# TensorE order of one tile: the kmat transpose and K times v placed behind the v products of graphs 0 and 1 of the next tile

## The diff under test

On TensorE, tile t's kmat transpose stood between the gravity chunks 1 and 2 of tile t + 1 and K times v behind chunk 3. Both now stand behind the v products of graphs 0 and 1 of tile t + 1; the v products of graphs 2 and 3 follow. The list of slots changes with it, and so the bank of most products. On ScalarE the copy of the transpose comes behind the gravity chunks, and the copies of v for graphs 0 and 1 come before the centering and wait until K times v of the same graph is done. On VectorE the low part of the transpose comes behind the gravity chunks, and the low parts of v for graphs 0 and 1 stand between the x1 rows. In the last iteration, with no v products at that place, the transpose and K times v come behind all gravity chunks.

```diff
--- before.py
+++ after.py
@@ -23,9 +23,10 @@
 
 
 SLOTS = ([("yl", 0, "cur"), ("yl", 1, "cur"), ("inv", 0, "prev"), ("yl", 2, "cur"), ("yl", 3, "cur"),
-          ("yg", 0, "cur"), ("yg", 1, "cur"), ("kT", 0, "prev"), ("yg", 2, "cur"), ("yg", 3, "cur")]
+          ("yg", 0, "cur"), ("yg", 1, "cur"), ("yg", 2, "cur"), ("yg", 3, "cur")]
+         + [("v", 0, "cur"), ("v", 1, "cur"), ("kT", 0, "prev")]
          + [("kv", g, "prev") for g in range(G)]
-         + [("v", g, "cur") for g in range(G)]
+         + [("v", 2, "cur"), ("v", 3, "cur")]
          + [("qT", 0, "prev")]
          + [("hT", k, "next") for k in range(4)]
          + [("qT", 1, "prev")]
@@ -34,8 +35,9 @@
 BANK = {(name, k): n % RING for n, (name, k, _) in enumerate(SLOTS)}
 
 
-K_STAGE = SLOTS.index(("kv", 3, "prev")) + 1
-LAST_SLOTS = (SLOTS[:K_STAGE]
+Y_STAGE = SLOTS.index(("yg", 3, "cur")) + 1
+LAST_SLOTS = (SLOTS[:Y_STAGE] + [("kT", 0, "prev")]
+              + [("kv", g, "prev") for g in range(G)]
               + [("v", 0, "cur"), ("v", 1, "cur"), ("inv", 0, "cur"), ("v", 2, "cur"), ("v", 3, "cur"),
                  ("kT", 0, "cur"), ("qT", 0, "prev"), ("qT", 1, "prev")]
               + [("kv", g, "cur") for g in range(G)]
@@ -465,7 +467,7 @@
                     mm = nc.tensor.matmul(dst[:], qT[:, g, k, :], q_rhs[:, k, :], start=(k == 0), stop=(k == C - 1))
                 mm.then_inc(ffn_done, 1)
 
-            def y_and_k(i):
+            def y_rows(i):
 
                 prev = not (isinstance(i, int) and i == 0)
                 if prev:
@@ -478,20 +480,21 @@
                 y_chunk(i, "yl", 3)
                 y_chunk(i, "yg", 0)
                 y_chunk(i, "yg", 1)
-                if prev:
-                    k_T(i, "prev")
                 y_chunk(i, "yg", 2)
                 y_chunk(i, "yg", 3)
-                if prev:
-                    k_v(i, "prev")
 
             def body(i):
                 prev = not (isinstance(i, int) and i == 0)
-                y_and_k(i)
+                y_rows(i)
                 if not prev:
                     pe.wait_ge(wvo_lo_out, C)
-                for g in range(G):
-                    v_rows(i, g)
+                v_rows(i, 0)
+                v_rows(i, 1)
+                if prev:
+                    k_T(i, "prev")
+                    k_v(i, "prev")
+                v_rows(i, 2)
+                v_rows(i, 3)
                 half_grams(i)
                 if prev:
                     q_T(i, "prev", 0)
@@ -503,7 +506,9 @@
 
             steps(pe, body)
 
-            y_and_k(LAST)
+            y_rows(LAST)
+            k_T(LAST, "prev")
+            k_v(LAST, "prev")
             half_grams(LAST)
             grams(LAST)
             v_rows(LAST, 0)
@@ -575,6 +580,8 @@
 
             def v_out(i, g):
                 act.wait_ge(v_done, G * i + g + 1)
+                if g < 2 and not (isinstance(i, int) and i in (0, LAST)):
+                    act.wait_ge(kv_done, G * (i - 1) + g + 1)
                 hi_part(v_hi[:, g, :], bank("v", g)[:]).then_inc(v_hi_out, 1)
 
             def half_gram_copy(t, half):
@@ -612,7 +619,7 @@
                     act.wait_ge(ffn_done, G * t + g + 1)
                     nc.scalar.activation(y[:, g, :], bank("ffn", g)[:], ACT.Copy, scale=q_scale_of(t)[:, g:g + 1]).then_inc(ffn_out, 1)
 
-            def y_and_k(i):
+            def y_rows_out(i):
                 prev = not (isinstance(i, int) and i == 0)
                 y_out(i, "yl", 0)
                 y_out(i, "yl", 1)
@@ -622,25 +629,24 @@
                 y_out(i, "yl", 3)
                 y_out(i, "yg", 0)
                 y_out(i, "yg", 1)
-                if prev:
-                    kT_out(i - 1)
                 y_out(i, "yg", 2)
                 y_out(i, "yg", 3)
+                if prev:
+                    kT_out(i - 1)
 
             def body(i):
                 prev = not (isinstance(i, int) and i == 0)
                 t = i - 1
-                y_and_k(i)
+                y_rows_out(i)
+                v_out(i, 0)
+                v_out(i, 1)
                 if prev:
                     center(t, 0)
-                v_out(i, 0)
-                if prev:
                     center(t, 1)
                     q_round(t, 0)
-                v_out(i, 1)
+                v_out(i, 2)
                 if prev:
                     q_round(t, 1)
-                v_out(i, 2)
                 v_out(i, 3)
                 half_gram_copy(i, 0)
                 half_gram_copy(i, 1)
@@ -653,7 +659,7 @@
 
             steps(act, body)
 
-            y_and_k(LAST)
+            y_rows_out(LAST)
             half_gram_copy(LAST, 0)
             center(LAST - 1, 0)
             half_gram_copy(LAST, 1)
@@ -845,19 +851,26 @@
                 dve.wait_ge(kT_hi_out, t + 1)
                 lo_part(kT_lo[:], bank("kT")[:], kT_hi[:]).then_inc(kT_lo_out, 1)
 
-            def x1_rows(t, half):
+            def x1_row(t, g):
+
+                if not (isinstance(t, int) and t in (0, LAST)):
+                    dve.wait_ge(y_ready, G * (t - 1) + g + 1)
+                dve.wait_ge(kv_done, G * t + g + 1)
+                nc.vector.tensor_tensor(x1_of(t)[:, g, :], bank("kv", g)[:], tile_x(t, g), ALU.add).then_inc(x1_ready, 1)
+
+            def x1_stats(t, half):
 
                 dst = x1_of(t)
-                for g in (2 * half, 2 * half + 1):
-                    if not (isinstance(t, int) and t in (0, LAST)):
-                        dve.wait_ge(y_ready, G * (t - 1) + g + 1)
-                    dve.wait_ge(kv_done, G * t + g + 1)
-                    nc.vector.tensor_tensor(dst[:, g, :], bank("kv", g)[:], tile_x(t, g), ALU.add).then_inc(x1_ready, 1)
                 dve.wait_ge(x1_ready, G * t + 2 * half + 2)
                 ln_stats(lambda g: dst[:, g, :], st2, mv2, ve2, (st2_ready, mv2_ready, ve2_ready), t, half)
                 dve.wait_ge(mv2_ready, G * t + 2 * half + 2)
                 s = slice(2 * half, 2 * half + 2)
                 nc.vector.tensor_scalar(neg_mean[:, s], mv2[:, s, 0], -1.0, None, ALU.mult).then_inc(neg_mean_ready, 1)
+
+            def x1_rows(t, half):
+                x1_row(t, 2 * half)
+                x1_row(t, 2 * half + 1)
+                x1_stats(t, half)
 
             def scales(t, half):
 
@@ -919,20 +932,22 @@
                 y_lo_chunk(i, "yg", 0)
                 y_lo_chunk(i, "yg", 1)
                 if prev:
-                    kT_lo_part(t)
                     ln1_rows(i + 1, (2, 3))
                     y_lo_chunk(i, "yg", 2)
                     y_lo_chunk(i, "yg", 3)
-                    x1_rows(t, 0)
+                    kT_lo_part(t)
+                    x1_row(t, 0)
+                    v_lo_rows(i, 0)
+                    x1_row(t, 1)
+                    v_lo_rows(i, 1)
+                    x1_stats(t, 0)
                     x1_rows(t, 1)
                     scales(t, 0)
-                    v_lo_rows(i, 0)
                     scales(t, 1)
-                    v_lo_rows(i, 1)
+                    v_lo_rows(i, 2)
                     q_rows(t, 0)
-                    v_lo_rows(i, 2)
+                    v_lo_rows(i, 3)
                     q_rows(t, 1)
-                    v_lo_rows(i, 3)
                     qT_rows(t, 0)
                 else:
                     y_lo_chunk(i, "yg", 2)
```

More of the change, by code:

```diff
@@ L480, in y_and_k, with body @@
                 y_chunk(i, "yg", 1)
+                y_chunk(i, "yg", 2)
+                y_chunk(i, "yg", 3)
+            def body(i):
+                prev = not (isinstance(i, int) and i == 0)
+                y_rows(i)
+                if not prev:
+                    pe.wait_ge(wvo_lo_out, C)
+                v_rows(i, 0)
+                v_rows(i, 1)
                 if prev:
                     k_T(i, "prev")
-                y_chunk(i, "yg", 2)
-                y_chunk(i, "yg", 3)
-                if prev:
                     k_v(i, "prev")
-            def body(i):
-                prev = not (isinstance(i, int) and i == 0)
-                y_and_k(i)
-                if not prev:
-                    pe.wait_ge(wvo_lo_out, C)
-                for g in range(G):
-                    v_rows(i, g)
+                v_rows(i, 2)
+                v_rows(i, 3)
                 half_grams(i)
@@ L624, in y_and_k @@
                 y_out(i, "yg", 1)
+                y_out(i, "yg", 2)
+                y_out(i, "yg", 3)
                 if prev:
                     kT_out(i - 1)
-                y_out(i, "yg", 2)
-                y_out(i, "yg", 3)
             def body(i):
```

## The computation

```python
def _L0_gnn_ref(h, causal_mask, W_lang, W_grav, W_V, W_O, gate_logit, log_sigma):
    z_l = jnp.einsum('bnd,ed->bne', h, W_lang)
    z_g = jnp.einsum('bnd,ed->bne', h, W_grav)
    v = jnp.einsum('bnd,ed->bne', h, W_V)
...
    zn = z_l / jnp.maximum(jnp.linalg.norm(z_l, axis=-1, keepdims=True), EPS)
    A_l = jnp.maximum(jnp.einsum('bnd,bmd->bnm', zn, zn), 0.0) * not_eye
    sq = jnp.sum(z_g * z_g, axis=-1, keepdims=True)
    d2 = jnp.maximum(sq + jnp.swapaxes(sq, -1, -2) - 2.0 * jnp.einsum('bnd,bmd->bnm', z_g, z_g), 0.0)
    sigma = jnp.exp(log_sigma)
    A_g = jnp.exp(-d2 / (2.0 * sigma * sigma)) * not_eye
    K_l = _row_stochastic_causal(A_l, causal_mask)
    K_g = _row_stochastic_causal(A_g, causal_mask)
    w_l = jax.nn.sigmoid(gate_logit)
    K = w_l * K_l + (1.0 - w_l) * K_g
    out = jnp.einsum('bnm,bmd->bnd', K, v)
    return jnp.einsum('bnd,ed->bne', out, W_O)
...
    x = x + _L0_gnn_ref(_layernorm(x, axis=-1), adj, ...)
    x = x + _L0_ffn_ref(_layernorm(x, axis=-1), L0_ffn_rhs)
```

## Where the time went without the edit

| | |
|---|---|
| median of 3 runs | 814.73 us (814.16 to 816.69) |
| profiled execution, span | 813.4 us |
| TensorE busy | 731.3 us (90%) |
| VectorE busy | 692.5 us (85%) |
| ScalarE busy | 340.1 us (42%) |
| GpSimd busy | 217.5 us (27%) |
| chain of waits | PE 54%, DVE 36%, issue 7% |
| mean granted clock of TensorE | 0.964 |

### Profiler output for the unedited kernel

How to read it: one execution, slowest core, us unless ns; L and a number is a source line. 1 busy time by engine, 2 the same in 40 slices (tenths; PEclk the granted TensorE clock), 3 DMA queues, 4 the chain that set the end, 5 groups by cost and what they waited for, 6 DMA issues and landing times.

```text
span 813.4 us, 12386 instructions
## 1 busy us (share of the span) xinstructions
PE 731.3 (90%) x3928; PEld 596.2 (73%) x3928; DVE 692.5 (85%) x1857; ACT 340.1 (42%) x593; POOL 217.5 (27%) x194
## 2 busy tenths in 40 slices
PE   7999997979979797997979899797988979799973
PEld 6878886868768686886868678686867868687751
DVE  4899979798897979979797997979799797978897
ACT  4423442534434353443535444253444425344351
POOL 0011024060421506033050603305060230605115
PEclk9999999999999999999999999999999999999997
DMA  7210101111020110202011020111102011100102
GB/s 261 104 53 1 53 1 52 52 52 52 0 103 0 52 52 25 78 0 78 25 52 52 0 103 0 55 48 52 52 0 103 0 52 52 52 0 1 53 0 104
DMA packets 20081, 39.08 MB, mean 48 GB/s; under 512 B 992, under 2 KB 1120, under 8 KB 20064
## 3 DMA queue, kind: packets, MB, share of 16 engines
q1 hardware_dynamic: 20064, 38.87, 13.6%
HBM read 22.09 MB, written 16.78 MB: 48 GB/s over the span
## 4 chain that ended last, share of the span: by engine, by line
PE 54%; DVE 36%; issue 7%; ACT 1%; DVEq 1%; DMA 1%; SPq 0%; POOL 0%
PE ring L306 35%; PE gram L402 11%; DVE ae L824 7%; DVE st L691 4%; DVE hT_lo L679 3%; DVE y_lo L679 3%; DVE ae L840 2%; DVE ae L801 2%; DVE deg L831 2%; PE ring L437 2%; PE ring L333 2%; DVE coef L838 2%; DVE ae L818 1%; PE ring L354 1%; DVE kmat L842 1%
## 5 line engine op out<-in xcount | busy, mean ns | idle before, releaser
L529 ACT ACTIVATE y_hi<-ring 128x512 fp32r<-128x512 f32 x130 | 77.8, 600 | 162.3 <-PE ring L306 159.4
L306 PE MATMUL ring<-wvo_hi,hT_lo 128*128 128x512 f32 x256 | 101.9, 398 | 0.0
L306 PE MATMUL ring<-wvo_hi,hT_hi 128*128 128x512 f32 x256 | 100.9, 394 | 0.9 <-DVE y_lo L679 0.9
L306 PE MATMUL ring<-wvo_lo,hT_hi 128*128 128x512 f32 x256 | 101.1, 395 | 0.0
L1022 POOL TENSOR_TENSOR rstd<-ve,minus_half 128x4 f32<-128x4 f32 x16 | 16.2, 1012 | 313.3 <-DVE ve L697 313.3
L679 DVE TENSOR_TENSOR y_lo<-ring,y_hi 128x512 fp32r<-128x512 f32 x130 | 84.5, 682 | 7.9 <-ACT y_hi L529 7.7
L1041 POOL TENSOR_TENSOR rstd<-ve,minus_half 128x2 f32<-128x2 f32 x32 | 22.4, 701 | 222.2 <-DVE ve L697 222.2
L1032 POOL TENSOR_TENSOR y<-y,x 128x512 f32<-128x512 f32 x60 | 80.0, 1333 | 4.7
L1030 POOL TENSOR_TENSOR y<-y,rhs_scale 128x512 f32<-128x512 f32 x60 | 79.4, 1323 | 0.0
L402 PE MATMUL gram<-y_lo,hT_hi 128*128 128x256 f32 x256 | 72.3, 283 | 0.0
L402 PE MATMUL gram<-y_hi,hT_hi 128*128 128x256 f32 x256 | 72.3, 283 | 0.0
(11 more groups left out here) (150 smaller groups left out, 1779.4 us busy)
## 6 DMA issues: line engine op xcount, KB each, us to landing
xr<-in_x_dram SPq DMA_DIRECT2D x16, 1024.0 KB, 5.3
out_dram<-y SPq DMA_DIRECT2D x15, 1024.0 KB, 4.3
xr<-in_L_gnn_W_lang_dram SPq DMA_DIRECT2D x4, 256.0 KB, 5.6
y<-in_L_gnn_W_O_dram SPq DMA_DIRECT2D x1, 1024.0 KB, 8.1
xr<-in_L_gnn_W_grav_dram SPq DMA_DIRECT2D x1, 1024.0 KB, 10.3
x<-in_L_gnn_W_V_dram SPq DMA_DIRECT2D x1, 1024.0 KB, 13.7
y<-in_L_ffn_rhs_dram SPq DMA_DIRECT2D x1, 1024.0 KB, 8.3
out_dram<-xr SPq DMA_DIRECT2D x4, 256.0 KB, 2.1
```

The costliest lines, as they stand in the source:

```text
L306: mm = nc.tensor.matmul(dst, lhs(a, k), rhs(b, k), start=(n == 0), stop=(n == last))
L529: return nc.scalar.activation(dst, src, ACT.Copy)
```

## A guess before measuring

TensorE's 4.27 us wait for VectorE's kmat would be filled only in part, new waits taking most back; VectorE's chain would end 0.1 to 0.2 us earlier per iteration. Fifteen iterations give 2 us, the last tile 1 us: 812 us, range 806 to 829.

## Timing with the edit

Change in run time: +1.6%.

The changed kernel takes 827.83 us (median of 4 runs, 826.7 to 829.73) against 814.66 us before (4 runs): the ratio is 1.0156, 95% interval 1.0137 to 1.0174. It is slower by 13 us, where 812 us was forecast.

The account below looks back on a forecast made before the run.

Parts of the forecast that it names:

- 2 us less for fifteen iterations: Loop: VectorE's last hT low part ends 0.1 to 0.2 us earlier per iteration, 2 us over fifteen.
- 1 us less for the last tile: Last tile: K times v follows kmat sooner, which gives 1 us more.
- The wait for the bank of language chunk 2: Middle iteration: TensorE idles 2.7 us before graph 0's v product, until VectorE's low part behind kmat frees its bank.
- the wait ahead of K times v: Middle iteration: no matmuls now hide the transpose's ScalarE copy and low part, so TensorE waits about 1.7 us.
- the banks that are freed late: Middle iteration, before the half grams: interleaved v copies free banks late, counted at 0.7 us.
- VectorE's later slack of 3.81 us: VectorE's idle before qT in the old kernel; starting x1 rows at 430.1 instead of 426.29 uses it up.
- the filled gap: Middle iteration: TensorE's 4.27 us idle, released by VectorE's kmat; the change was to fill it only in part.
- The strongest way to the other side: Loop: lower 1.2 GHz TensorE clock puts about 1.2 us ahead of K times v, giving about 829 us; slower had 0.35.
- the 2.7 us gap: Middle iteration: TensorE's remaining idle from 418.7 to 421.4, before the v product of graph 0.

## Afterwards

### Why the prediction was wrong

The main cause of the 13 us: products that stand close together on TensorE got the same PSUM bank in the first and the last iteration, which skip or reorder part of the slot list. Giving these two iterations (0 and 15) their old banks, with nothing else changed, brought iteration 0 from 33.31 back to 27.89 us and iterations 14 and 15 together from 126.18 to 121.00 us: 10.6 us in the profiled executions. The fastest run fell by 10.05 us, the median by 6.6 us (827.83 to 821.26 us, ten runs); the ten runs had mean clocks from 0.994 down to 0.978.

The measured 827.83 us lies inside the stated 806 to 829 us, near its upper end. That is luck: the end was set by a mechanism of the loop, and most of the loss came from outside it.

- The prediction priced one middle iteration and multiplied by fifteen. This step failed. It forecast 2 us less for fifteen iterations and 1 us less for the last tile. Iteration 0 has no term in the sum. The moved products do not exist there; but the bank of a product is its place in the full list modulo 6, so moving slots changes banks there too. The v products of graphs 1 and 2, with nothing between them, were both on bank 4. TensorE waited 3.30 us for VectorE's low part of the first, which stands behind VectorE's rounding of the last product's matrix, and then issued 13 matmuls at 0.43 us instead of 0.23 us, at the lower clock (0.90 over the iteration, 1.00 before). In the run with VectorE freeing another bank earlier the same wait of 3.30 us cost iteration 0 4.2 us, with 8 slow matmuls.
- The last tile was forecast to gain 1 us, as K times v would follow kmat sooner. That stretch lost 4.62 us. The first transpose waited 2.35 us for the low part of gravity chunk 0, which has its bank and is done about 1.8 us after kmat (before, it waited 2.72 us for kmat itself); then v 2 behind v 1 waited 1.37 us and the second transpose behind v 3 1.41 us, each for the low part that had to empty the bank it shares with the product just ahead. These two waits are new. The q transpose waited 0.97 us and had waited 1.10 us before, so it is no part of the loss. With the old banks v 2 and the second transpose did not wait, and K times v began 4.20 us after kmat's start, where it was 4.73 us before and 4.61 us in the change. The stretch was then 0.6 us shorter than before, in one execution each. So the forecast gain is there in part, and the banks took more.
- Iteration 1 was counted as a middle one. It isn't: before, TensorE never waited in it (45.21 us busy of 45.21 us), so there was no gap to fill, and the new waits are pure loss: 1.41 us behind the transpose, 0.23 us for a bank, and 2.61 us over the iteration. With the transpose one v product earlier that iteration took 45.74 us; with its old order it took 45.22 us.
- The middle iteration was priced well. The wait for the bank of language chunk 2 was forecast at 2.7 us and was 2.75 us, the wait ahead of K times v at 1.7 us and was 1.49 us, the banks that are freed late at 0.7 us together and were two waits of 0.23 us, behind each of which the next product started 0.40 us late. K times v was forecast 9.1 us after kmat's start and came 9.13 us after it, the half grams 18.2 us and came 18.62 us after it (18.70 us before). The period was forecast to shrink by 0.1 to 0.2 us; the ten loop iterations at full clock take 47.83 us on average, the twelve of before 47.91 us. That VectorE's later slack of 3.81 us would be used up exactly was also seen: from kmat to the qT row it is 25.26 us against 25.1 us. The change in the loop alone left its stages where they were (575.57 us for twelve iterations, 574.96 before).
- What the filled gap gave went to the new waits. With VectorE freeing the bank of language chunk 2 before the gravity edges the iteration took 45.05 us instead of 47.84 us and the kernel 788.56 us in one run; with the transpose one v product earlier, which removes the 1.49 us wait, an iteration at full clock took 45.82 us.
- The strongest way to the other side was named as the clock: 829 us if the 2.7 us gap lowered it in every iteration, at 1.2 us each. The number comes near the result for another reason. In the profiled execution 2 of 12 loop iterations had the lower clock, at 1.55 us each, 3.1 us in all; without them the loop stage would be 1.0 us shorter than before. With the change in the loop alone the spans of ten runs went from 811.9 us at clock 0.991 to 822.3 us at 0.977, and the median was 3.9 us above the kernel before. So this cost is real but differs from run to run. How many iterations it hits in an execution without a trace is inferred, not shown.

The Trainium skill, "Perfetto Trace Analysis", section "Matmuls", says that independent groups of matmuls should rotate through different PSUM banks, so that the emptying of one overlaps the next. The runs with the old banks agree: two neighbours on one bank cost 5.42 us in a single iteration (4.2 us in another execution, where fewer matmuls were slow).

### What to carry to other kernels

When buffers are dealt out by position in a list, print the table for every variant of the iteration (first, second, loop, last) before and after a reorder, and look for neighbours with one number; a branch that leaves slots out breaks the rotation. Price those variants by their own rows, for a gap that the loop has may not exist there. And when work is moved into a gap, list what each moved item waits for: here the first item needed a bank whose reader stood behind the very operation that had made the gap, and one moved read in the reader's program was worth 2.8 us per iteration. Measure each variant in several runs: with the same loop the times scattered over 11 us here.

### What the runs showed of the hardware

The granted clock after a gap of TensorE followed the length of the gap, but not strictly. Of the twelve loop iterations of each profiled execution, none was at the lower clock where the longest gap was 1.49 us; two, three and one of twelve where it was 2.75 us (the change, the change with the old banks, the change in the loop alone); ten of twelve with the transpose earlier, where the longest gap was 2.74 us in lowered iterations and in full ones alike (3.23 us in those of 47.85 us); and all twelve with 4.27 us. Outside the loop, in the last iteration, matmuls slowed to 0.43 us behind waits of 2.35 and 1.41 us (the change, and the kernel with the bank freed early) and of 1.75 and 1.41 us (transpose earlier), but not behind 1.86 and 1.47 us (old banks). So between 1.5 and 4.3 us the length of the gap alone does not tell; what else decides was not tried. A lowered loop iteration cost about 1.5 us, as matmuls were issued at 0.43 us instead of 0.23 us for a while. Equal iterations with equal gaps of 2.75 us fell on both sides, and the times of such a kernel scatter, 813.92 to 824.83 us in ten runs with mean clocks from 0.991 to 0.976, while the kernel before, whose clock fell in all twelve iterations of its profiled execution and was 0.960 to 0.964 on average in every run, spread from 813.34 to 818.29 us in nineteen.

The Trainium skill, "TensorE: Matmul & The Clock Gate", section "HAM oscillation — how this bites in real kernels", describes a kernel whose clock falls at the wait of every pass, so that the ramp is paid each time. The kernel before agrees, with 0.96 in all twelve iterations; the gaps of 2.75 us show a middle ground, paid in some passes only.
